# Another order of the engines' work in a two-layer attention kernel: split roots, state sums and next rows earlier

**Trace summary.** One profiled execution on the slowest core, in us unless ns is written; L12 is line 12 of the kernel. 1 busy time (PEld: TensorE's weight loads), 2 busy tenths in 40 slices (PEclk: granted clock), 3 DMA queues, 4 the chain that ended last, 5 costly groups with the idle time before them and its releaser, 6 DMA issues.

```text
span 2082.8 us, 49017 instructions
## 1 busy us (share of the span) xinstructions
PE 1938.6 (93%) x15282; PEld 1668.4 (80%) x15282; DVE 1791.2 (86%) x5354; ACT 1153.7 (55%) x2734; POOL 973.5 (47%) x941
## 2 busy tenths in 40 slices
PE   5899999999999999999999999999999999999997
PEld 3788888888888888888787888877888778888786
DVE  6898898899898899889878888888988988888885
ACT  4465565566555556556545555555555655555553
POOL 3454544555554555554344434444444545344440
PEclk9999999999999999999999999999999999999998
DMA  5011000000000000100221011110111111111100
GB/s 191 18 31 31 19 29 25 28 20 30 28 19 25 30 19 29 30 19 30 69 64 37 28 36 33 30 40 27 36 35 29 34 33 30 35 31 32 38 22 24
DMA packets 81153, 72.78 MB, mean 35 GB/s; under 512 B 13484, under 2 KB 74344, under 8 KB 81096
## 3 DMA queue, kind: packets, MB, share of 16 engines
q1 hardware_dynamic: 81096, 72.05, 11.4%
HBM read 42.64 MB, written 16.78 MB: 29 GB/s over the span
## 4 chain that ended last, share of the span: by engine, by line
PE 47%; DVE 27%; issue 14%; POOL 8%; ACT 2%; DVEq 1%; SPq 0%; POOLq 0%; DMA 0%; ACTq 0%
PE bank L1403 31%; PE bank L1408 9%; PE bank L1415 6%; POOL inv_norm L648 6%; DVE prob L1002 4%; DVE prob L988 4%; ACT xT L767 2%; DVE sq_sum L1284 2%; DVE qk_sum L1296 2%; POOL k_carry L707 2%; DVE mix_work L1248 1%; DVE mix_work L1269 1%; DVE row_inv L997 1%; DVE row_min L988 1%; DVE h_n L1241 1%
## 5 line engine op out<-in xcount | busy, mean ns | idle before, releaser
L1403 PE MATMUL bank<-hT_n,w_s 128*128 128x128 f32 x3072 | 417.8, 288 | 17.5 <-ACT gel L888 16.8
L1403 PEld LDWEIGHTS bank<-hT_n,w_s 128*128 128x128 f32 x3072 | 379.2, 198 | 49.7 <-ACT gel L888 24.2
L798 ACT ACTIVATE prob<-prob,row_min 128x256 f32<-128x256 f32 x512 | 256.6, 503 | 160.9 <-DVE row_min L988 160.6
L1408 PE MATMUL bank<-wqkv_s,xT 128*128 128x512 f32 x1152 | 314.7, 408 | 15.7 <-DVE xT L1179 12.8
L691 POOL TENSOR_TENSOR rot_other<-raw,rot_t 128x256 f32<-128x256 f32 x256 | 187.7, 765 | 235.8 <-ACT raw L767 235.8
L648 POOL TENSOR_TENSOR inv_norm<-sq_clip,half_neg 128x16 f32<-128x16 f32 x64 | 218.4, 3412 | 91.4 <-DVE sq_clip L1287 91.3
L1408 PEld LDWEIGHTS bank<-wqkv_s,xT 128*128 128x128 f32 x1152 | 205.7, 190 | 67.3 <-DVE xT L1179 24.5
L988 DVE CUSTOM_DVE_ANT_0 prob<-bank,table,inv_norm 128x256 f32<-128x256 f32 x512 | 226.0, 478 | 2.3 <-issue 2.3
L1002 DVE TENSOR_SCALAR prob<-prob,row_inv 128x256 f32<-128x256 f32 x512 | 207.5, 447 | 9.1
L1403 PE MATMUL bank<-w_s,hid 128*128 128x256 f32 x768 | 195.2, 384 | 0.5 <-DVE hid L1332 0.5
L767 ACT ACTIVATE pT<-bank 128x512 f32<-128x512 f32 x256 | 145.0, 606 | 72.1 <-PE bank L1415 71.9
(11 more groups left out here) (182 smaller groups left out, 4261.5 us busy)
## 6 DMA issues: line engine op xcount, KB each, us to landing
k_prev<-k_carry SPq DMA_DIRECT2D x32, 224.0 KB, 2.5
x_s<-in_L_attn_x SPq DMA_DIRECT2D x32, 128.0 KB, 2.1
rot_s<-in_rotary SPq DMA_DIRECT2D x64, 64.0 KB, 2.0
rows_normalised<-xh SPq DMA_DIRECT2D x32, 128.0 KB, 1.7
y_n<-rows_normalised SPq DMA_DIRECT2D x32, 128.0 KB, 2.1
x_between_layers<-x SPq DMA_DIRECT2D x32, 128.0 KB, 1.7
s_between_passes<-s_out SPq DMA_DIRECT2D x32, 128.0 KB, 1.7
x_s<-x_between_layers SPq DMA_DIRECT2D x32, 128.0 KB, 2.1
```

What stands on the lines that cost most here:

```text
L798: ins = act.activation(prob[:, h, :], prob[:, h, :], ACT.Exp, bias=row_min[:, c:c + 1], scale=-1.0, accum_out=row_sum[:, c:c + 1])
L1403: return pe.matmul(out, lhsT, rhs, start=first, stop=last)
L1408: ins = pe.matmul(out, halved(left[:, a]), halved(right[:, b]), start=first and n == 0, stop=last and n == 2)
```

**Starting point.**

- median of 3 runs (lowest to highest): 2095.14 us (2093.2 to 2096.72)
- the profiled execution: its time, its span: 2084.63 us, 2082.8 us
- mean granted TensorE clock: 0.984 of full speed
- busy, TensorE / VectorE: 1938.6 us (93%) / 1791.2 us (86%)
- busy, ScalarE / GpSimd: 1153.7 us (55%) / 973.5 us (47%)
- the chain that ended last, by engine: TensorE 47%, VectorE 27%, issue 14%, GpSimd 8%

**Reference program.**

```python
x  = input                                  # 4096 x 256
xn = layernorm(x)
# linear attention
v, p = split(ln(xn) @ W_in); q = softmax(ln(xn) @ Wq + bq); k = softmax(ln(xn) @ Wk + bk)
k = (1 - smear) * k + smear * k_of_the_row_before
a = tril((q / s) @ (k / s).T * decay)       # s = exp(log_scale)
o = (a / (a.sum(-1) + eps)) @ v
s_out = ln(silu(p) * o @ W_out)
# two layers of
h = shift_token(x)                          # second half of the columns from the row before
q, k, v = split(h @ wqkv); q = l2norm(q) * qs; k = l2norm(k) * ks; q, k = rotary_xpos(q, k)
x = x + softmax(masked 8 * q @ k.T over own and previous window) @ v @ wo
a, g = split(ln(shift_token(x)) @ w1 + b1); x = x + (a * gelu(g)) @ w2 + b2
# end
out = input + s_out * silu(x)
```

**Patch.** The orders of the steps are changed, and one root is cut in two; the arithmetic is the same.

- In odd iterations GpSimd takes the inverse norms of the keys first (8 of the 16 columns, `invk`) and those of the queries later (`invq`), after the gate and the decayed keys and queries. In even iterations the halves follow one another.
- VectorE, in odd iterations: `weigh("b0")` goes behind the maximum of q and k, `p` ahead of the square sums, the softmax sum is taken of k alone and that of q later, and the low half of the second attention output (`low_out(a, 2, ...)`) goes ahead of the gated products of the MLP and of the keys' normalisation. In the second layer the joining (`finish_u`, `finish_out`) moves behind the last attention scores.
- VectorE, in even iterations: the state is added ahead of the residual.
- ScalarE takes the tanh of the gate ahead of the exponentials of q and k.
- The rows of the next iteration are transposed, copied and cut into halves at the end of the iteration before, among its last products, instead of at the iteration's start. `mlp_out(m, 0, 2)` moves behind the transposes in odd iterations.
- On the DMA queue, the loads for the keys' shift go ahead of those of the joining.

```diff
                         pool.wait_ge(proj_dve.sem, proj_dve.at("cos", u.back(1)))
-                        pool.wait_ge(proj_pool.sem, proj_pool.at("inv", u.back(1)))
+                        pool.wait_ge(proj_pool.sem, proj_pool.at("invq", u.back(1)))
                     u, p = proj, proj.parity
                     pool.wait_ge(proj_dve.sem, proj_dve.at("clip", u))
-                    root(inv_norm[:, p, :], sq_clip[:, :], 2 * H).then_inc(proj_pool.done("inv"), 1)
+                    root(inv_norm[:, p, H:2 * H], sq_clip[:, H:2 * H], H).then_inc(proj_pool.done("invk"), 1)
+                    if one is None:
+                        root(inv_norm[:, p, 0:H], sq_clip[:, 0:H], H).then_inc(proj_pool.done("invq"), 1)
                 if one is not None:
                                        ALU.mult).then_inc(mix_pool.done("qdec"), 1)
+                if proj is not None and one is not None:
+                    root(inv_norm[:, proj.parity, 0:H], sq_clip[:, 0:H], H).then_inc(proj_pool.done("invq"), 1)
...
+            def turned_x(proj):
+                act.wait_ge(proj_pe.sem, proj_pe.at("xt", proj))
+                if proj.back(1).exists():
+                    act.wait_ge(proj_dve.sem, proj_dve.at("xl", proj.back(1)))
+                if window(proj).low > 0:
+                    copy(halved(xT[:, :, 1, 0:1]), halved(xT[:, :, 1, P:P + 1])).then_inc(proj_act.done("halo"), 1)
+                else:
+                    copy(halved(xT[:, :, 1, 0:1]), zero_col[:, :].unsqueeze(1).to_broadcast([P, 2, 1]))\
+                        .then_inc(proj_act.done("halo"), 1)
+                act.wait_ge(proj_act.sem, proj_act.at("halo", proj))
+                copy(halved(xT[:, 0, :, 1:P + 1]), proj_bank[:, 0:D].rearrange("p (c t) -> p c t", c=DC))\
+                    .then_inc(proj_act.done("xt"), 1)
+            def turned_rows(one):
+                act.wait_ge(rows_pe.sem, rows_pe.at("xt", one))
+                copy(halved(xhT[:, 0, :, :]), mix_bank[0][:, 0:D].rearrange("p (c t) -> p c t", c=DC))\
+                    .then_inc(mix_act.done("xt"), 1)
+                nxt, one_next = following(i)
+                if i.low == 0:
+                    turned_x(proj)
...
+                    act.wait_ge(mix_dve.sem, mix_dve.at("p", one))
+                    act.activation(p_tanh, p_lin, ACT.Tanh, scale=0.5).then_inc(mix_act.done("tanh"), 1)
                     act.wait_ge(mix_pool.sem, mix_pool.at("sub", one))
                     act.activation(qk, qk, ACT.Exp).then_inc(mix_act.done("exp"), 1)
-                if one is not None:
-
-                    act.wait_ge(mix_dve.sem, mix_dve.at("p", one))
-                    act.activation(p_tanh, p_lin, ACT.Tanh, scale=0.5).then_inc(mix_act.done("tanh"), 1)
                 if i.low in WO_CUT:
...
+                if nxt is not None:
+                    turned_x(nxt)
+                if one_next is not None:
+                    turned_rows(one_next)
...
+                if step == "a0":
+                    dve.wait_ge(proj_pool.sem, proj_pool.at("invq", a))
...
+            def finish_u(f):
+                w = window(f)
+                dve.wait_ge(fin_act.sem, fin_act.at("tanh", w))
+                dve.scalar_tensor_tensor(y_tanh, y_tanh, 1.0, x2[:, :], ALU.add, ALU.mult)\
+                   .then_inc(fin_dve.done("u"), 1)
+                dve.wait_ge(s_loaded, 16 * (w.number() + 1))
+                dve.wait_ge(fin_dve.sem, fin_dve.at("u", w))
+                dve.tensor_tensor(s_in, y_tanh, s_in, ALU.mult).then_inc(fin_dve.done("us"), 1)
+            def finish_out(f):
+                w = window(f)
+                dve.wait_ge(xin_loaded, 16 * (w.number() + 1))
+                dve.wait_ge(fin_dve.sem, fin_dve.at("us", w))
+                dve.tensor_tensor(x_in[:, :], s_in, x_in[:, :], ALU.add).then_inc(fin_dve.done("out"), 1)
+            def gated(m):
+                bias = b1_s[layer(m)]
+                dve.wait_ge(mlp_pe.sem, mlp_pe.at("a0", m))
+                dve.wait_ge(mlp_act.sem, mlp_act.at("g0", m))
+                for j in range(4):
+                    ins = dve.scalar_tensor_tensor(hid[:, j, :], mlp_bank[1][:, j * P:(j + 1) * P],
+                                                   bias[:, j:j + 1], gel[:, j, :], ALU.add, ALU.mult)
+                ins.then_inc(mlp_dve.done("a0"), 1)
+                u_next, one_next = following(i)
                 if i.low in QKV_CUT:
-                if u is not None:
-                    dve.wait_ge(proj_act.sem, proj_act.at("xt", u))
-                    low_x(xT[:, :, :, 1:P + 1], proj_bank).then_inc(proj_dve.done("xl"), 1)
-                if one is not None:
-                    dve.wait_ge(mix_act.sem, mix_act.at("xt", one))
-                    low_x(xhT, mix_bank[0]).then_inc(mix_dve.done("xl"), 1)
+                if i.low == 0:
+                    low_turned_x(u)
...
-                if f is not None:
-                    w = window(f)
-                    dve.wait_ge(fin_act.sem, fin_act.at("tanh", w))
-                    dve.scalar_tensor_tensor(y_tanh, y_tanh, 1.0, x2[:, :], ALU.add, ALU.mult)\
-                       .then_inc(fin_dve.done("u"), 1)
-                    dve.wait_ge(s_loaded, 16 * (w.number() + 1))
-                    dve.wait_ge(fin_dve.sem, fin_dve.at("u", w))
-                    dve.tensor_tensor(s_in, y_tanh, s_in, ALU.mult).then_inc(fin_dve.done("us"), 1)
-                    dve.wait_ge(xin_loaded, 16 * (w.number() + 1))
-                    dve.wait_ge(fin_dve.sem, fin_dve.at("us", w))
-                    dve.tensor_tensor(x_in[:, :], s_in, x_in[:, :], ALU.add).then_inc(fin_dve.done("out"), 1)
...
                 if i.low == 2:
                     fold(0)
-                if a is not None:
-                    weigh("b0", a)
                 if one is not None:
                     dve.wait_ge(mix_pe.sem, mix_pe.at("k", one))
                     dve.tensor_tensor(qk[:, ME:2 * ME], mix_bank[1][:, :], bias_mix[:, 3, :], ALU.add)\
                     dve.wait_ge(mix_dve.sem, mix_dve.at("k", one))
                     dve.tensor_reduce(qk_max[:, :], heads(qk), AX_X, ALU.max).then_inc(mix_dve.done("max"), 1)
                 if a is not None:
+                    weigh("b0", a)
+                if a is not None:
                     scores("b1", a, att_bank[0])
+                if one is not None:
+                    dve.wait_ge(mix_pe.sem, mix_pe.at("p", one))
+                    dve.tensor_tensor(p_lin, mix_bank[1][:, :], bias_mix[:, 1, :], ALU.add)\
+                       .then_inc(mix_dve.done("p"), 1)
+                if f is not None:
+                    finish_u(f)
+                    if one is None:
+                        finish_out(f)
                 if i.low == 1:
                     halve_out()
...
                     weigh("b1", a)
                 if one is not None:
-                    dve.wait_ge(mix_pe.sem, mix_pe.at("p", one))
-                    dve.tensor_tensor(p_lin, mix_bank[1][:, :], bias_mix[:, 1, :], ALU.add)\
-                       .then_inc(mix_dve.done("p"), 1)
                     dve.wait_ge(mix_act.sem, mix_act.at("exp", one))
-                    dve.tensor_reduce(qk_sum[:, :], heads(qk), AX_X, ALU.add).then_inc(mix_dve.done("sum"), 1)
+                    dve.tensor_reduce(qk_sum[:, MH:2 * MH], heads(qk[:, ME:2 * ME]), AX_X, ALU.add)\
+                       .then_inc(mix_dve.done("sum"), 1)
                     dve.wait_ge(mix_dve.sem, mix_dve.at("sum", one))
...
                     dve.tensor_tensor(k_keep[:, :], k_norm[:, :], keep_s[:, :], ALU.mult)\
                        .then_inc(mix_dve.done("kw"), 1)
-                    dve.tensor_tensor(q_eps[:, :], qk_sum[:, 0:MH], head_eps[:, :], ALU.mult)\
-                       .then_inc(mix_dve.done("qeps"), 1)
-                if one is not None:
+                    if f is not None:
+                        finish_out(f)
                     dve.wait_ge(mix_pe.sem, mix_pe.at("v", one))
                     dve.tensor_tensor(v_mix[:, :, 0:MD], heads(mix_bank[0][:, :]), heads(bias_mix[:, 0, :]),
                                       ALU.add).then_inc(mix_dve.done("v"), 1)
...
-                if m is not None:
-                    bias = b1_s[layer(m)]
-                    dve.wait_ge(mlp_pe.sem, mlp_pe.at("a0", m))
-                    dve.wait_ge(mlp_act.sem, mlp_act.at("g0", m))
-                    for j in range(4):
-                        ins = dve.scalar_tensor_tensor(hid[:, j, :], mlp_bank[1][:, j * P:(j + 1) * P],
-                                                       bias[:, j:j + 1], gel[:, j, :], ALU.add, ALU.mult)
-                    ins.then_inc(mlp_dve.done("a0"), 1)
+                if m is not None and one is None:
+                    gated(m)
                 if one is not None:
                     dve.wait_ge(mix_pool.sem, mix_pool.at("kkeep", one))
                     dve.wait_ge(k_shifted, 48 * one.number() + 32)
```

(108 more changed lines are left out.)

**Effect.** Run time went down by 2.7%.

The changed kernel takes 2036.8 us (median of 4 runs, 2032.32 to 2041.12) against 2094.17 us before (4 runs, 2092.79 to 2096.72): a ratio of 0.9725, 95% interval 0.971 to 0.9739. The forecast was 2035 us. The profiled execution took 2037.04 us, its span is 2035.3 us.

The account below looks back on a forecast made before the run. TensorE was taken as the bound, busy 1938.6 of 2082.8 us, VectorE next at 1791.2 us. Five waits sum to 88.9 us; two thirds, 60 us, come back: 2095 - 60 = 2035 us, range 2008 to 2078 us.

Parts of the forecast that it names:

- The sum: TensorE's waits of 28.1 + 20.8 + 16.8 + 12.8 + 10.4 = 88.9 us, of which two thirds, 60 us, were counted as gain.
- The joining: Second layer: TensorE's 20.8 us of waits for q and k go because the joining moves behind them.
- The gates: TensorE's 16.8 us of waits for the MLP's gates shrink as the exponentials start earlier.
- The strongest way to end slower: VectorE truly limits odd iterations; the later joining, awaited by second-layer gates, adds 0.5 us in 32 iterations: about 2111 us.
- The output product's wait: 28.1 us for the attention output's low half go: halved root gives keys up to 1.7 us earlier; low half precedes normalisation.
- The turned rows: TensorE's 12.8 us of waits for the transposed rows go as their turning moves forward.
- The state: TensorE's 10.4 us of waits for the state go as its adding on VectorE moves forward.

**Why the prediction was right.**

The main cause of the 57 us: VectorE comes earlier to the steps that TensorE waits for, above all in the second layer, where the joining's two products and a sum no longer stand ahead of the weighing of the attention rows (their multiplication by the inverse of their sum). With the joining alone put back, the changed kernel took 2092.1 us, as much as before; moved alone on the kernel before, it gave 17 us, so its place is worth the rest only together with the other orders. The 57 us are a net: with the rows turned at their old, later place the kernel took 2003.7 us, so that the early turning hid some 33 us of what the other orders won. Of the waits the forecast named, 83.6 of 88.9 us went.

- **The sum.** The forecast took two thirds of 88.9 us, for waits that would turn up again, and came within 2 us. The third that it gave back was right in size by luck: new waits of 51.4 us came (19.9 for the keys' low half, 15.0 for the first scores, 8.1 for the queries' low half, 5.5 for the first output's low half, 2.9 for the keys' sum), and against them stood 10.7 us for the weighed rows and 5.4 us of busy time that it had not counted. 83.6 + 10.7 + 5.4 - 51.4 = 48.3 us, close to the 47.5 us between the two spans. The medians are 57 us apart; the profiled execution of before ran 10 us under its median. Its first iterations are the likely place: its second maximum of q and k starts at 116.0 us, that of every other kernel here at 122.5 to 126.9 us, also with the joining moved alone, which changes no engine's work up to there. That is not shown, as no longer execution of the kernel before was profiled.
- **The joining** was counted as 20.8 us, the wait for the sum of q and k. This term was mis-sized most, since the parts do not add. Alone on the kernel before the move gave 17 us, and without it the changed kernel lost 55 us. Three things were missing: the wait for the weighed rows in even iterations (0.8 us each); VectorE's weighing, which grows longer beside GpSimd's products and its subtraction (with the joining back, 2.32 us for two instructions against 1.15 us); and TensorE's clock, which falls behind some of these waits. In half of the second layer's pairs before, 16 products after such a wait took 3.6 us where they take 2.0 us, at a granted clock of 0.54.
- **The gates.** The strongest way to end slower was that the gates would wait longer for the later joining. That is real: with the joining moved alone they made TensorE wait 2.3 us in odd iterations of the second layer, 42.8 us in all against 16.8 us. In the changed kernel p and the tanh stand ahead, and 0.6 us are left. Adding only those two to the moved joining took the gates' wait away, but a pair of iterations of the second layer fell by just 0.4 us, to 62.5 us: the time went into waits further down VectorE's queue.
- **The output product's wait**, 28.1 us, went as forecast, and one of its two reasons was enough. With the low half put back behind the keys' normalisation the time stayed at 2036.9 us; with the root whole again as well it was 2067.7 us and 24.3 us of the wait were back. The halved root carries that term once the low half is late. The converse, an early low half with a whole root, was not run.
- **The turned rows** failed as a step. The forecast counted 12.8 us of gain. The waits for them went, all but one, but turning the rows at the end of the iteration before made TensorE stand at the keys' low half (0.6 us) and later at the first scores (about 0.5 us) in every pair. At the keys' low half it is not their input that the transposes lack: they write the bank from which VectorE still has to read the keys. With the rows turned late the kernel took 2003.7 us: the early turning cost 33 us.
- **The state**, 10.4 us: its wait is gone, also with the rows turned late. Its move was not tried alone.

**What to carry to other kernels.**

A list of waits tells which steps are late, not what each is worth: on an engine that is nearly full, parts of a reordering stand in for one another or need one another, so take each part out of the finished kernel as well as putting it alone on the old one. Work that has its result late, such as a joining at the end of a pipeline, belongs behind every step that another engine waits for, and moving it asks what it now stands ahead of. Work brought forward to fill a queue must find its inputs made, and the place that it writes free, by then: here TensorE stood 1.1 us a pair of iterations at it and behind it, where at the old place it waited 0.4 us.

**What the runs showed of the hardware.**

VectorE's weighing of a 128x256 tile has no fixed price. The groups of VectorE's table for that instruction in the second layer (1130 to 1960 us), in the kernel before, the changed one, and the changed one with the joining back (busy us, mean ns of one):

```profile
L1002 DVE TENSOR_SCALAR prob<-prob,row_inv 128x256 f32<-128x256 f32 x208 | 99.5, 520 | 3.7
```
```profile
L1024 DVE TENSOR_SCALAR prob<-prob,row_inv 128x256 f32<-128x256 f32 x216 | 74.0, 385 | 3.8
```
```profile
L1024 DVE TENSOR_SCALAR prob<-prob,row_inv 128x256 f32<-128x256 f32 x204 | 110.5, 583 | 3.6
```

The same instruction takes 385, 520 or 583 ns on average by where the order puts it: two of them take 0.62 us when GpSimd stands idle and 1.10 to 2.32 us while it multiplies or subtracts; the longest began right behind a subtraction of 1.92 us. The Trainium skill, page "SBUF — State Buffer", section "Who interferes with whom", says that VectorE and GpSimd share one port pair that is locked for a whole instruction, and that `tensor_scalar` is among the operations that can take it. The numbers beside products and subtractions agree. Those beside GpSimd's roots do not: in the changed kernel 61 weighings ran wholly within a root of 1.6 to 1.8 us, and each took about 0.35 us, as when GpSimd is idle.

A wait of TensorE can cost more than itself. Some waits were followed by a lower granted clock, in the changed kernel with the joining back (0.57 over 4.0 us, behind a wait of 1.7 us) and in the kernel before (0.54 over 3.6 us, behind one of 0.8 us), that is, mostly the lower level of 1.2 GHz; afterwards the clock was 1.00. In the kernel before (from:to, us; busy of PE, PEld, DVE, ACT, POOL; granted clock, DMA share, GB/s):

```profile
1276.50:1280.10 3.60, 3.60 (x20) 3.48 (x20) 3.43 (x12) 2.38 (x5) 0.29 (x1) 0.54 0.08 26
```

Other waits of 0.8 us, in the other half of the second layer's pairs, were followed by no fall; what sets this was not settled. The Trainium skill, page "TensorE: Matmul & The Clock Gate", section "What's actually happening", knows just these two levels, which fits the rows.
